# Expert weights and gathered rows turned by VectorE in 32x32 blocks instead of by TensorE

## What was changed

The weights are loaded as four quarters of columns, each on 32 partitions, into one landing buffer `nat` that all three kinds share in turn. VectorE transposes 32x32 blocks from there into `turned`, one buffer for each kind, and ScalarE and VectorE make the high and low parts from that, in pairs of blocks of 1024 elements. The gather fetches the rows in four quarters too, by four indirect DMAs from an index table `x_rows_at`, and VectorE turns them into `xt`. The middle of a tile is still transposed by TensorE, into a PSUM tensor of its own (`ps_m`). The core of the diff:

```diff
+                nc.vector.memset(quads[:, TILES:], 0.0)
+                link(nc.vector.tensor_scalar(quads[:, 0:TILES], found, -1.0, 0.0, ALU.add, ALU.max))
+                for a in range(4):
+                    for b in range(4):
+                        last = nc.vector.tensor_scalar(self.x_rows_at[a * Q:(a + 1) * Q, b, :], quads[b * Q:(b + 1) * Q, :],
+                                                       4.0, float(a), ALU.mult, ALU.add)
+                link(last)
...
-            gate_nat = sb("gate_nat", [P, IB, D])
-            up_nat = sb("up_nat", [P, IB, D])
-            down_nat = sb("down_nat", [P, DB, I])
...
+            UNIT = 8 * BANK
+            PAIRS = 4
+            gate_d = self.gate.rearrange("e (b s) (a h) -> e a s b h", s=Q, a=4)
+            up_d = self.up.rearrange("e (b s) (a h) -> e a s b h", s=Q, a=4)
+            down_d = self.down.rearrange("e (b s) (a i) -> e a s b i", s=Q, a=4)
+            nat = sb("nat", [P, UNIT])
+            nat_in, = self.sems(ctx, name, "nat_in")
+            def load_nat(sp, source, e):
+                rows = source[e] if isinstance(e, int) else source[bass.ds(e, 1)].rearrange("o a s b h -> (o a) s b h")
+                for a in range(4):
+                    dst = nat[a * Q:(a + 1) * Q, :].rearrange("s (b h) -> s b h", b=source.shape[3])
+                    sp.dma_start(dst, rows[a]).then_inc(nat_in, 16)
...
+            ps_m = self.ps(ctx, f"{name}_ps_m", [P, I])
...
+                def load_after(kind, e, source, e_next):
+                    sp.wait_ge(turned_done[kind], e * PAIRS + PAIRS)
+                    load_nat(sp, source, e_next)
+                if not routing:
+                    load_nat(sp, gate_d, 0)
+                load_after(GATE, 0, up_d, 0)
+                load_after(UP, 0, gate_d, 1)
+                load_after(GATE, 1, up_d, 1)
+                load_after(UP, 1, down_d, 0)
+                load_after(DOWN, 0, gate_d, 2)
+                with sp.Fori(1, E - 2) as j:
+                    load_after(GATE, j + 1, up_d, j + 1)
+                    load_after(UP, j + 1, down_d, j)
+                    load_after(DOWN, j, gate_d, j + 2)
+                load_after(GATE, E - 1, up_d, E - 1)
+                load_after(UP, E - 1, down_d, E - 2)
+                load_after(DOWN, E - 2, gate_d, E - 1)
+                load_after(GATE, E, up_d, E - 1)
+                load_after(UP, E, down_d, E - 1)
...
+                    for b in range(4):
+                        nc.gpsimd.indirect_dma_start(
+                            xg[t.par][:, b * 256:(b + 1) * 256], None, self.xn.rearrange("n (a h) -> (n a) h", a=4),
+                            bass.IndirectOffsetOnAxis(ap=x_at[t.par][:, b:b + 1], axis=0)).then_inc(xg_in[t.par], 16)
...
+                def down(e):
                     for h in range(2):
                         for k in range(IB):
                             w = GU + 2 * k + h
+                            if h == 0 and k % 2 == 0:
+                                pe.wait_ge(lo_done[DOWN], e * PAIRS + (k + 2))
                             mm = three_pass(nc, ps_o[:, h * BANK:(h + 1) * BANK], m_hi[:, k, :], m_lo[:, k, :],
...
+                def tile(t, last=False):
+                    first = isinstance(t.n, int) and t.n == 0
+                    e = expert_of(pe, t.n)
+                    if not first:
+                        pe.wait_ge(mid_done, t.n)
+                    when(pe, used > t.n, lambda: up(t, e), lambda: pe.drain().then_inc(gu_done, 1))
+                    if not first:
+                        e_before = expert_of(pe, t.n - 1)
+                        pe.wait_ge(mlo_done, t.n)
+                        if not (isinstance(t.n, int) and t.n == 1):
+                            pe.wait_ge(added, t.n - 1)
+                        down(e_before)
+                    pe.wait_ge(mid_done, t.n + 1)
                     if not first:
                         pe.wait_ge(mlo_done, t.n)
                     for k in range(IB):
+                        mm = nc.tensor.transpose(ps_m[:, k * P:(k + 1) * P],
+                                                 mid[:, k * P:(k + 1) * P], self.ident[:])
                     mm.then_inc(mt_done, 1)
                     if not last:
+                        e_next = expert_of(pe, t.n + 1)
                         pe.wait_ge(xlo_done, t.n + 2)
+                        pe.wait_ge(silu_done, t.n + 1)
+                        when(pe, used > t.n + 1, lambda: gate(At(t.n + 1, None, 1 - t.par), e_next),
+                             lambda: pe.drain().then_inc(gate_done, 1))
...
+                def hi(kind, e):
+                    for i in range(PAIRS):
+                        act.wait_ge(turned_done[kind], e * PAIRS + (i + 1))
+                        nc.scalar.copy(w_hi[:, block_of(kind, i), :].rearrange("p k w -> p (k w)"),
+                                       turned_pair(kind, i)).then_inc(hi_done[kind], 1)
...
+                    def body(e_next, e_down):
+                        if not last:
+                            x_parts(At(t.n + 1, None, 1 - t.par))
+                        act.wait_ge(gate_done, t.n + 1)
+                        if not (isinstance(t.n, int) and t.n == 0):
+                            act.wait_ge(mt_done, t.n)
+                        nc.scalar.activation(by_block(mid), by_column(ps_g), ACT.Silu).then_inc(silu_done, 1)
+                        if e_next is not None:
+                            hi(GATE, e_next)
+                            act.wait_ge(gu_done, t.n + 1)
+                            hi(UP, e_next)
+                        act.wait_ge(mt_done, t.n + 1)
+                        nc.scalar.copy(m_hi[:].rearrange("p k t -> p (k t)"), ps_m[:]).then_inc(mhi_done, 1)
+                        if e_down is not None:
+                            if not isinstance(e_down, int):
+                                act.wait_ge(down_done, t.n)
+                            hi(DOWN, e_down)
...
+                def turn(kind, e, first=False):
+                    u = unit(kind, e)
+                    dve.wait_ge(nat_in, u * 64 + 64)
+                    if not first:
+                        dve.wait_ge(lo_done[kind], e * PAIRS)
+                    for i in range(PAIRS):
+                        if kind == DOWN:
+                            src = nat[:].rearrange("p (b k r) -> p k b r", k=IB, r=Q)[:, i]
+                            dst = turned_pair(kind, i).rearrange("p (b s) -> p b s", s=Q)
+                        else:
+                            src = nat[:].rearrange("p (b k r) -> p b k r", k=DB, r=Q)[:, :, 2 * i:2 * i + 2, :]
+                            dst = turned_pair(kind, i).rearrange("p (k b s) -> p b k s", k=2, s=Q)
+                        nc.vector.transpose(dst, src).then_inc(turned_done[kind], 1)
+                def lo(kind, e):
+                    for i in range(PAIRS):
+                        dve.wait_ge(hi_done[kind], e * PAIRS + (i + 1))
+                        hi = w_hi[:, block_of(kind, i), :].rearrange("p k w -> p (k w)")
+                        nc.vector.tensor_tensor(w_lo[:, block_of(kind, i), :].rearrange("p k w -> p (k w)"),
+                                                turned_pair(kind, i), hi.bitcast(F32), ALU.subtract
+                                                ).then_inc(lo_done[kind], 1)
+                def turn_x(t, first=False):
+                    dve.wait_ge(xg_in[t.par], t.half * 64 + 64)
+                    if not first:
+                        dve.wait_ge(xlo_done, t.n)
+                    nc.vector.transpose(xt[:].rearrange("p k (b s) -> p b k s", s=Q),
+                                        xg[t.par][:].rearrange("p (b k r) -> p b k r", b=4, r=Q)).then_inc(xt_done, 1)
...
+                    def body(e_next, e_down):
+                        if not last:
+                            x_parts(At(t.n + 1, None, 1 - t.par))
+                        if e_next is not None:
+                            lo(GATE, e_next)
+                        dve.wait_ge(silu_done, t.n + 1)
+                        dve.wait_ge(gu_done, t.n + 1)
+                        nc.vector.tensor_tensor(by_block(mid), by_block(mid), by_column(ps_u), ALU.mult).then_inc(mid_done, 1)
+                        if e_down is not None:
+                            turn(UP, e_down + 1)
+                        if e_next is not None:
+                            lo(UP, e_next)
+                        dve.wait_ge(mhi_done, t.n + 1)
+                        nc.vector.tensor_tensor(m_lo[:].rearrange("p k t -> p (k t)"), ps_m[:],
+                                                m_hi[:].rearrange("p k t -> p (k t)").bitcast(F32),
+                                                ALU.subtract).then_inc(mlo_done, 1)
+                        if not last:
+                            turn_x(At(t.n + 2, t.half + 1, t.par))
+                        if not first:
+                            accumulate(t.n - 1)
```

(117 more changed lines are left out.)

113 lines of the change are left out of this document (13 added, 100 removed).

## What the kernel has to compute

```python
x = x + 0.5 * ffn(layernorm(x), ...)
x = x + attention(layernorm(x), wq, wk, wv, wo, inv_freq)   # per row, softmax over 16 x 16 heads
x = x + 0.5 * ffn(layernorm(x), ...)

def ffn(x, gate, up, down, topk_idx, topk_w):       # gate, up: [32, 512, 1024]; down: [32, 1024, 512]
    xs = x[rows sorted by expert]                    # 16384 rows in all
    g = ragged_dot(xs, gate.T, group_sizes)
    u = ragged_dot(xs, up.T, group_sizes)
    o = ragged_dot(silu(g) * u, down.T, group_sizes) * weight
    return zeros.at[token].add(o)
```

## The kernel as it stood

| | |
|---|---|
| median of 3 runs | 8000.51 us (7999.35 to 8005.12) |
| the profiled execution | 8010.78 us, span 8009.1 us |
| TensorE matmul (PE) busy | 7684.8 us (96%) |
| TensorE weight load (PEld) busy | 6216.1 us (78%) |
| VectorE (DVE) busy | 3354.2 us (42%) |
| ScalarE (ACT) busy | 2465.5 us (31%) |
| GpSimd (POOL) busy | 894.4 us (11%) |
| mean DMA rate | 128 GB/s |

### One profiled run, no edit

One profiled execution on the slowest core, in us unless ns is written; L12 is line 12 of the kernel. 1 busy time (PEld: TensorE's weight loads), 2 busy tenths in 40 slices (PEclk: granted clock), 3 DMA queues, 4 the chain that ended last, 5 costly groups with the idle time before them and its releaser, 6 DMA issues. The chain is left out here.

```text
span 8009.1 us, 129143 instructions
## 1 busy us (share of the span) xinstructions
PE 7684.8 (96%) x41168; PEld 6216.1 (78%) x41169; DVE 3354.2 (42%) x5606; ACT 2465.5 (31%) x4359; POOL 894.4 (11%) x1350
## 2 busy tenths in 40 slices
PE   5999999999999978999989999899999999999998
PEld 2788888888888866888767777678888888888886
DVE  8333333333333326666653344333333333333332
ACT  6222222222222214555542222222222222222221
POOL 0111111111111110000000000011111111111111
PEclk9999999999999998999989999999999999999999
DMA  8434444444444421111122222344344344444442
GB/s 307 142 141 142 149 148 139 149 140 145 148 149 143 156 87 70 47 47 47 47 82 87 107 110 97 122 152 148 136 156 149 135 146 144 147 140 153 150 147 87
DMA packets 308589, 1028.99 MB, mean 128 GB/s; under 512 B 24098, under 2 KB 24610, under 8 KB 304160
## 3 DMA queue, kind: packets, MB, share of 16 engines
q1 hardware_dynamic: 175456, 587.51, 20.2%
q0 software_dynamic: 114624, 406.90, 15.0%
q10 hardware_dynamic: 18432, 33.56, 1.1%
HBM read 816.07 MB, written 239.08 MB: 132 GB/s over the span
## 5 line engine op out<-in xcount | busy, mean ns | idle before, releaser
L76 PE MATMUL m_ps_u<-m_w_hi,m_x_hi 128*128 128x512 f32 x2112 | 895.4, 424 | 10.5 <-issue 9.8
L76 PE MATMUL m_ps_g<-m_w_hi,m_x_hi 128*128 128x512 f32 x2112 | 895.9, 424 | 4.7 <-DVE m_x_lo L884 4.7
L76 PE MATMUL m_ps_o<-m_w_hi,m_m_hi 128*128 128x512 f32 x2112 | 880.2, 417 | 7.9 <-issue 7.9
L78 PE MATMUL m_ps_o<-m_w_hi,m_m_lo 128*128 128x512 f32 x2112 | 838.7, 397 | 0.0
L77 PE MATMUL m_ps_o<-m_w_lo,m_m_hi 128*128 128x512 f32 x2112 | 837.9, 397 | 0.0
L77 PE MATMUL m_ps_g<-m_w_lo,m_x_hi 128*128 128x512 f32 x2112 | 837.6, 397 | 0.0
L77 PE MATMUL m_ps_u<-m_w_lo,m_x_hi 128*128 128x512 f32 x2112 | 836.7, 396 | 0.0
L78 PE MATMUL m_ps_g<-m_w_hi,m_x_lo 128*128 128x512 f32 x2112 | 835.9, 396 | 0.0
L78 PE MATMUL m_ps_u<-m_w_hi,m_x_lo 128*128 128x512 f32 x2112 | 835.2, 395 | 0.0
L884 DVE TENSOR_TENSOR m_x_lo<-m_ps_x,m_x_hi 128x1024 fp32r<-128x1024 f32 x268 | 328.3, 1225 | 1139.9 <-ACT m_x_hi L839 1139.9
L839 ACT CAST m_x_hi<-m_ps_x 128x1024 fp32r<-128x1024 f32 x268 | 272.1, 1015 | 1290.2 <-PE m_ps_x L730 1290.2
(11 more groups left out here) (270 smaller groups left out, 14023.0 us busy)
## 6 DMA issues: line engine op xcount, KB each, us to landing
m_gate_nat<-n_L_ffn_gate_weight_dram SPq DMA_DIRECT2D x64, 2048.0 KB, 7.7
m_up_nat<-in_L_ffn_up_weight_dram SPq DMA_DIRECT2D x64, 2048.0 KB, 7.7
m_down_nat<-n_L_ffn_down_weight_dram SPq DMA_DIRECT2D x64, 2048.0 KB, 10.9
attention_weights<-s_prob_t ACTq DMA_DIRECT2D x128, 256.0 KB, 2.4
v_prob_t<-attention_weights SPq DMA_DIRECT2D x32, 1024.0 KB, 5.8
r_x_rows<-in_L_attn_x_dram SPq DMA_DIRECT2D x8, 2048.0 KB, 8.5
normalized_rows<-r_x_rows SPq DMA_DIRECT2D x8, 2048.0 KB, 6.6
s_xt<-after_first_moe SPq DMA_DIRECT2D x32, 512.0 KB, 3.3
```

What stands on the lines that cost most here:

```text
L76: nc.tensor.matmul(out, x_hi, w_hi, start=start, stop=False)
L78: return nc.tensor.matmul(out, x_lo, w_hi, start=False, stop=stop)
```

## Forecast, written ahead of the run

TensorE was taken to bound both expert stages: 8000 - 870 (transposes) + 840 (switch stalls) + 90 (clock) + 20 (stage starts) = 8080 us, range 7600 to 8750 us; slower by over 0.2% had chance 0.57, faster 0.38.

## Timing with the edit

The kernel now needs 11.7% more time.

The changed kernel takes 8938.04 us (median of 4 runs, 8937.92 to 8941.01) against 7999.93 us before: 1.1172 times as long, with a 95% interval from 1.1153 to 1.1192. The profiled execution has a span of 8936.3 us, against 8009.1 us.

A forecast was written before the change was run, and what follows sets the result against it.

The forecast's parts named there:

- the mechanism of the stall: At expert switches, one landing buffer chains turns and loads; TensorE stalls 13 to 14 us at about 62 switches, 840 us.
- What is taken away from TensorE, 870 us of transposes: On TensorE, 24 transpose groups fewer for each of 64 expert loads, 660 us, and 268 row transposes fewer, 212 us.
- VectorE's prices, 1.1 to 1.2 us for a turn or split of 1024 elements: On VectorE, a turn or split costs about what the 1024-element subtraction does, so 4.6 us for a kind.
- The loads of up and down, estimated at 10 and 12 us: At a switch, loads in smaller pieces on 32 partitions take 10 and 12 us, against 7.7 and 10.9 us before.
- The clock, 1 to 2 us a gap and 90 us in all: TensorE's granted clock may drop in each switch's gap, costing 1 to 2 us each, 90 us.
- The slower start of the two stages, 20 us: At the start of each expert stage, a slower beginning costs some 20 us.
- The strongest way to the other side: Quarters land in 7.7 us each, down is half split at 46.5 us, stall 7 us, time near 7640 us.
- A block transpose twice as long as the subtraction: On VectorE, a block transpose taking twice the subtraction's time would add over 10 us to each switch.

## Review

### Why the prediction was wrong

The forecast was 8080 us, in a range from 7600 to 8750 us, with slower as the likelier side; the kernel took 8938.04 us against 7999.93 us. The direction was right, and so was the mechanism of the stall: a chain of turns and loads through one buffer. The length of the loads in it was not, and the fetch of code was no term at all.

**The main cause.** At each of 64 expert switches TensorE stands still for 21.5 us (1377.6 us in all), until the new expert's down weights have been loaded, turned and split. They come last in a chain through a single landing buffer: gate turned, up loaded (16.0 us), turned (4.6 us), down loaded (14.4 us), turned, half split. VectorE waits for each load in its program order. With the same work and the same waits, but only 1/16 to 1/32 of each unit's bytes loaded, the kernel took 7259.31 us and the wait was gone. So the change does take its work off TensorE; the larger part of what it costs is the two transfers in series. The fetch of code, below, is the smaller part.

**What is taken away from TensorE, 870 us of transposes: it holds as far as it can be seen.** With hardly anything loaded the kernel was 743 us faster than before, with 44 us of waits for the middle product, a tail of 129 us after the last matmul (28 us before the change) and the slower stage starts still in it.

**VectorE's prices, 1.1 to 1.2 us for a turn or split of 1024 elements: right.** They took 1.21 us, and the gate turn ended 20 us after the last gate product of the old expert, as had been said (in one switch the product ended at 1052.9 us and the turn at 1072.9 us).

**The loads of up and down, estimated at 10 and 12 us: this is the step that failed.** They took 16.0 and 14.4 us from turn to turn, 8.4 us more together. TensorE went on at 1114.9 us, 62 us after the product's end and not 53.5, and the stall was 21.5 us and not 13 to 14 us: 1377.6 us in all in place of 840, 538 us of the miss of 858 us. The estimate had been set a little above the 7.7 and 10.9 us of the large loads before. Four runs give the parts; the weights lie in the wrong places in three of them, with the same bytes and the same work, so they show what a load costs and can't be used as they are. With one DMA on 128 partitions and pieces of 4 and 2 KB the kernel took 8128.98 us, and the loads 9.6 and 9.7 us; small pieces alone made that 8367.71 us, and four DMAs of 32 partitions alone made it 8710.31 us. The change has both. The quarters are thus worth 570 to 581 us and the piece size 228 to 239 us. With quarters a packet of the load queue took about 1.4 times as long (76 against 53 ns with small pieces, 214 against 150 ns with large ones, estimated from the queue's share of the 16 DMA engines). The Trainium skill (SBUF — State Buffer, section "Door 1: The DMA port swizzle") says that 32 neighbouring partitions reach only 8 of the 16 ports by which DMAs write the memory. The trace agrees in direction, 13.7 against 9.6 us for an up unit of large pieces, but four DMAs in place of one are in that difference too.

**What was not in the sum: the fetch of code.** The change writes the code of a tile on VectorE and ScalarE four times, once for each case of switching. With one copy and a branch around each part, the kernel took 8587.01 us, 351 us less. The instruction queue went from 423 to 27 packets, TensorE's wait for the middle product from 199.0 to 20.8 us, and the end after the last matmul from 128 to 29 us. The Trainium skill (Runtime: NRT & Kernel Launch, section "Instruction fetch mechanics") says that a taken branch to code outside the two pages held makes the engine fetch it by DMA before it goes on; the trace agrees, with a wait of 11.87 us on VectorE right after a 2 MB load was issued, in which the instruction queue moved 3 packets. Of its packets 333 lie in the second expert stage and 8 in the first; why the same code is fetched so much more often in the second wasn't tried.

**The clock, 1 to 2 us a gap and 90 us in all: right for the stalls it was meant for, too small for the kernel.** The granted clock fell to 0.50 in the gaps; restarting cost 1.2 us in one switch and 2.6 us in the next. Against the run with hardly anything loaded, TensorE was busy for 94 us more with one copy of the code and the same 64 stalls (6866.3 against 6772.3 us), 1.5 us a stall, and for 158 us more in the changed kernel (6930.6 us), where the waits for the middle product come on top.

**The slower start of the two stages, 20 us: too small by some 20 us.** TensorE waited there 79.1 us for the first rows in the changed kernel. Before, it waited 20.4 us for its sequencer and 18.8 us for the first gate weights, so the difference is some 40 us.

**Added up,** what lies above the forecast is 538 us for the down stall, 155 us for the middle product's waits beyond those with hardly anything loaded, 68 us for the clock, and 109 us by which even the run with hardly anything loaded (7259.31 us) lies above the forecast without its stall and clock (7150 us), most of it the tail. That adds up to 870 us, against a miss of 858 us.

**The strongest way to the other side** was that loads as fast as before, at 7.7 us, give a stall of 7 us and 7640 us. It did not come about, and would not have made 7640 us with the code as it is: with loads in the old form, of 9.6 and 9.7 us, the stall was 10.4 us and the time 8128.98 us. **A block transpose twice as long as the subtraction** was named against it, with over 10 us more at each switch; the transpose took 1.21 us, so it did not come about either, and the time still ended above the range, through the loads and the code.

**A step that failed behind the prediction as well:** loading and turning down before up was expected to bring 7450 to 7750 us, and brought 8538.05 us. The down stall went from 1377.6 to 214.2 us, but the wait for the middle product grew from 199.0 to 860.8 us, as that stood behind a turn on VectorE that waited for its load. No run has the single copy of the code and the other order together, so whether the idea can end below the kernel before is open.

### What to carry to other kernels

When work is moved off the engine that sets the time, draw the chain of whatever feeds its new place, with each load's full time from the release of the buffer to the data there. An engine that waits in program order for a DMA also holds up the small operations behind it, so a load has to be there before the engine comes to it, or what the busy engine needs has to stand ahead of the wait. And a load in another form is another load: measure it for one tile before its time is put into a sum.

### What the runs showed of the hardware

- Four DMAs of 32 partitions each bring 2 MB to the memory in 12.6 to 16.0 us, from the end of one turn to the start of the next, and one DMA of 128 partitions in 9.6 to 11.5 us, with the same sizes of pieces and the same traffic beside it. The packets of that queue took about 1.4 times as long with the four.
- A block transpose of 128x1024 float32 on VectorE takes 1.21 us, as much as an elementwise subtraction of that shape.
- Copies of a loop body for each case can cost more than branches in one body: here 351 us of 8938 us, and single waits of up to 13.2 us on VectorE that the profile shows as "issue". The packets of the instruction queue tell where they lie.
- Gaps on TensorE cost more than their length: for the same 32880 matmuls it was busy for 6772.3 us with hardly any gaps, 6930.6 us with 64 gaps of 21.5 us and some shorter ones, and 7029.3 us with 136 shorter gaps (214.2 and 860.8 us in all).
